# A graph network's second layer: block sums kept in SBUF, tiles divided at block borders, a carried maximum

## The edit

Layer 1 keeps one accumulator in SBUF, `acc`, with 264 words for each of the 49 blocks of 128 nodes. A tile whose edges lie in two blocks is taken once for each of them, so there are up to 832 tiles, in 52 groups; setup makes the list of tiles, their source rows, positions, flags and border keys. The maximum of a node is carried from tile to tile and from group to group; where it grows, the block's sums are scaled down. VectorE adds each tile's sums from PSUM into `acc`: twelve of a group's sixteen additions follow the four weight multiplications, four lie in the next group. TensorE turns the one-hot tiles, and ScalarE copies them out as the matrix for the sums. The stores of the parts, the scatter of scores in the node stage and the merge phase are gone; the output phase divides, adds and normalises from SBUF.

```diff
 # node stage, GpSimd
-            pipeline(pool, [(0, add_pair), (3, deviation), (2, mix), (6, scatter)])
+            pipeline(pool, [(0, add_pair), (3, deviation), (2, mix)])
 # layer 1, GpSimd
                 for t in range(GROUP):
-                    pool.wait_ge(agg_done, g * GROUP + (t + 1))
-                    pool.sem_inc(pool_waited, 1)
+                    if t % QUARTER == 0:
+                        pool.wait_ge(agg_done, g * GROUP + (t + QUARTER))
+                        pool.sem_inc(pool_waited, 1)
                     gather(r, t)
 # layer 1, TensorE
+                pe.wait_ge(scores_ready, g + 1)
+                nc.tensor.transpose(psE[:, 0:P], score..., K["ident"][:, :]).then_inc(scores_turned, 1)
+                if not last:
+                    turn_onehot(g + 1, 0)
+                pe.wait_ge(ends_ready, g + 1)
+                nc.tensor.matmul(psM[0:NH, ENDS:ENDS + 2 * GROUP], head_of[:, :], ends...).then_inc(ends_turned, 1)
+                if not last:
+                    turn_onehot(g + 1, 1)
+                pe.wait_ge(carries_ready, g + 1)
+                nc.tensor.matmul(psM[:, CARRY:CARRY + 2 * GROUP], head_to[:, :], carry...)
+                nc.tensor.matmul(psE[:, SHRINK:SHRINK + NH], ones[:, :], drops[:, :]).then_inc(carries_turned, 1)
+                if not last:
+                    dst_scores(g + 1)
+                pe.wait_ge(max_ready, g + 1)
+                nc.tensor.transpose(psM[:, 0:P], top[:, :], K["ident"][:, :]).then_inc(max_turned, 1)
+                pe.wait_ge(same_kept, g * 2 + 2)
                 for t in range(GROUP):
-                    if t >= 4:
-                        pe.wait_ge(part_ready, g * GROUP + (t - 3))
+                    if t >= 4 or not first:
+                        pe.wait_ge(acc_done, g * GROUP + (t - 3))
                     nc.tensor.matmul(psU[t % 4][:, 0:XW], same[r][:, t, :], feats[r][:, t, :])
 # layer 1, ScalarE
-                for t in range(GROUP):
-                    act.wait_ge(agg_done, g * GROUP + (t + 1))
-                    nc.scalar.copy(part[r][:, t, 0:XW], psU[t % 4][:, 0:XW]).then_inc(part_ready, 1)
-                    ...
+                    for half in range(2):
+                        keep_same(g + 1, 1 - r, half)
+                nc.scalar.activation(shrink[:, :], psE[:, SHRINK:SHRINK + NH], ACT.Exp).then_inc(shrink_ready, 1)
 # layer 1, VectorE
+            def add_sums(g, tiles, blocks):
+                for t in tiles:
+                    dve.wait_ge(agg_done, g * GROUP + (t + 1))
+                    if t or not isinstance(g, int) or g:
+                        dve.wait_ge(acc_done, g * GROUP + t)
+                    rows = flat(acc[:, bass.ds(blocks[t % PACK], 1), :])
+                    nc.vector.tensor_tensor(rows, rows, psU[t % 4][:, 0:XW], ALU.add).then_inc(acc_done, 1)
...
                 if not last:
-                    find_node(g + 1, (r + 1) % SETS, u + (r + 1) // SETS)
+                    find_node(g + 1, 1 - r)
...
-                segment_max(nc, c, turned[:, 0:P], turned[:, P:2 * P + 1], P, run).then_inc(max_ready, 1)
-                if not last:
-                    compare(g + 1, (r + 1) % SETS)
+                c.link(nc.vector.tensor_tensor_scan(run[:, :], flags[r][:, 0:P], psE[:, 0:P], LOW, ALU.add, ALU.max))
+                c.link(nc.vector.tensor_tensor_scan(local..., flags..., run..., LOW, ALU.add, ALU.max))
+                nc.vector.tensor_tensor(ends..., tile_of..., local..., ALU.mult).then_inc(ends_ready, 1)
+                if not first:
+                    blocks = tile_words(g - 1, 3)
+                    add_sums(g - 1, (12, 13), blocks)
+                    c.link(nc.vector.tensor_copy(forth[:, 0:1], forth[:, GROUP:GROUP + 1]))
+                dve.wait_ge(ends_turned, g + 1)
+                c.link(nc.vector.tensor_tensor_scan(forth..., anew[:, at], psM[0:NH, ...], forth[:, 0:1], ALU.add, ALU.max))
+                c.link(nc.vector.tensor_tensor_scan(back..., apart..., psM[0:NH, ...], LOW, ALU.add, ALU.max))
+                c.link(nc.vector.scalar_tensor_tensor(newmax[:, :], back..., lane0..., forth..., ALU.add, ALU.max))
+                nc.vector.tensor_tensor(carry[:, 0, :], ...)
+                nc.vector.tensor_tensor(carry[:, 1, 0:GROUP - 1], ...)
+                c.link(nc.vector.tensor_tensor(drop[:, :], forth[:, 0:1], newmax[:, :], ALU.subtract))
+                nc.vector.tensor_scalar(drops[:, :], K["ident"][0:NH, 0:NH], drop[:, 0:1], None, ALU.mult).then_inc(carries_ready, 1)
+                if not first:
+                    add_sums(g - 1, (14, 15), blocks)
+                dve.wait_ge(carries_turned, g + 1)
+                c.link(nc.vector.tensor_tensor(picked..., psM[:, CARRY:...], tile_of..., ALU.mult))
+                c.link(nc.vector.tensor_reduce(enter[:, :], picked[:, :, :], AX.X, ALU.add))
+                c.link(nc.vector.tensor_tensor_scan(run[:, :], flags[r][:, 0:P], local[:, :], enter[:, 0:1], ALU.add, ALU.max))
+                nc.vector.tensor_tensor_scan(top..., flags..., run..., enter[:, 1:2], ALU.add, ALU.max).then_inc(max_ready, 1)
+                blocks = tile_words(g, 0)
+                if not first:
+                    dve.wait_ge(shrink_ready, g + 1)
+                    c.link(nc.vector.tensor_scalar(factor[:, :], shrink[:, :], goes_on..., stays..., ALU.mult, ALU.add))
+                    rows = acc[:, bass.ds(blocks[0], 1), :]...
+                    c.link(nc.vector.tensor_tensor(rows, rows, factor..., ALU.mult))
...
-                for q in range(GROUP // 4):
+                for q in range(4):
                     ...
                     nc.vector.tensor_tensor(f3, f3, w3, ALU.mult).then_inc(weighted, 1)
+                for q in range(3):
+                    if q >= 1:
+                        blocks = tile_words(g, q)
+                    add_sums(g, range(q * QUARTER, (q + 1) * QUARTER), blocks)
 # the merge phase: left out whole (49 gathers of own rows, 98 matmuls, a store of T2)
 # output phase, after
+            for u in range(NI):                        # GpSimd, 7 units of 7 blocks
+                pool.wait_ge(divided, u + 1)
+                nc.gpsimd.tensor_tensor(y[u % 2][:, :, :], acc[:, u * UNR:(u + 1) * UNR, 0:H], x1[...], ALU.add).then_inc(summed, 1)
+                if u >= 1:
+                    deviation(u - 1)
+                nc.vector.tensor_tensor(f, f, den[:, at, :]..., ALU.mult).then_inc(divided, 1)   # VectorE, one for each unit
 # setup, at its end: the list of tiles
+            for c in range(XC):                        # XC = 8, 104 rows each
+                pool.indirect_dma_start(xrows[:, c, :], None, D["EX"], ...xtile_i[:, c:c + 1]...).then_inc(gathered, 16)
+            ... (some 45 short VectorE instructions ahead of it and behind it)
+            sp.dma_start(D["lo_rows"]..., xlo[:, :, :]).then_inc(x_out, 16)
+            sp.dma_start(D["flag_rows"]..., xrows[:, :, 0:P]).then_inc(x_out, 16)
+            sp.dma_start(D["keys"]..., xkeysT[:, :]).then_inc(x_out, 16)
```

More of the change, by code:

```diff
@@ L31 @@
 XW = H + NH
-PW = H + 2 * NH
+XT = 832
+XG = XT // GROUP
+XC = 8
+XQ = XT // XC
+BT = NB + 1
 EPS = 1e-5
@@ L42 @@
 assert NB == NG
+assert XT >= NT + NB - 1 and XT % (2 * GROUP) == 0 and XQ <= P and XQ % PACK == 0
 assert NB % UNR == 0 and NT % CH == 0
@@ L226, in setup_phase @@
         begin = m.sb("begin", [P, NB])
-        full = m.sb("full", [P, NB])
+        any_in = m.sb("any_in", [P, NB])
+        less = m.sb("less", [CQ, CH, BT])
+        first_tile = m.sb("first_tile", [BT, 1])
+        first_tile_i = m.sb("first_tile_i", [BT, 1], I32)
+        first_rows = m.sb("first_rows", [BT, P])
+        limit = m.sb("limit", [P, 1])
+        part_of = m.sb("part_of", [BT, 1])
+        spread = m.sb("spread", [BT, 2, BT])
+        whole = m.sb("whole", [P, BT])
+        begin_tile = m.sb("begin_tile", [P, BT])
+        begin_lane = m.sb("begin_lane", [P, BT])
+        crossed = [m.sb(f"crossed{i}", [P, NB]) for i in range(2)]
+        tiles_of = m.sb("tiles_of", [P, NB])
+        holds = m.sb("holds", [P, NB])
+        xnum_i = m.sb("xnum_i", [P, XC], I32)
+        xnum = m.sb("xnum", [P, XC])
+        xhot = m.sb("xhot", [XQ, XC, NB])
+        xblock = m.sb("xblock", [XQ, XC])
+        xtile = m.sb("xtile", [XQ, XC])
+        xtile_i = m.sb("xtile_i", [XQ, XC], I32)
+        xlow = m.sb("xlow", [XQ, XC])
+        xlo = m.sb("xlo", [XQ, XC, P], BF16)
+        xkeys = m.sb("xkeys", [XQ, 5, XC])
+        xkeysT = m.sb("xkeysT", [5 * XC, XQ])
         cross = m.sb("cross", [P, NB])
@@ L512, in _ @@
             pipeline(pe, [(0, turn_x), (1, project)])
+            pe.wait_ge(ask, 9)
+            nc.tensor.matmul(psR[:, 0:2 * BT], ones[0:BT, :], spread[:, :, :].rearrange("p n b -> p (n b)"),
+                             start=True, stop=True).then_inc(answer, 1)
+            pe.wait_ge(ask, 10)
+            for c in range(XC):
```

(160 more changed lines are left out.)

631 lines of the change are left out of this document (237 added, 394 removed).

## The program it belongs to

```python
# layer 0: msg = relu([h[src], h[dst], attr] @ W1.T + b1) @ W2.T + b2; agg = segment_sum(msg, src); GRU(agg, h)
x = _layernorm(x + layer0(x, edge_index, edge_attr))
# layer 1
s_u = x @ W_u.T + b_u                      # 6250 x 8
s_v = x @ W_v.T
e = s_u[src] + s_v[dst]
e = jnp.where(e >= 0, e, 0.2 * e)
m = jax.ops.segment_max(e, dst, num_segments=n_nodes)
e_exp = jnp.exp(e - m[dst])
denom = jax.ops.segment_sum(e_exp, dst, num_segments=n_nodes)
probs = e_exp / denom[dst]
msg = x.reshape(n_nodes, 32, 8)[src] * probs[:, None, :]
out = jax.ops.segment_sum(msg, dst, num_segments=n_nodes)
x = _layernorm(x + out)
```

## The kernel as it stood

| | |
|---|---|
| median of three runs | 4572.87 us |
| the profiled execution | 4565.92 us, span 4563.8 us |
| busy share of the span: PE, DVE, ACT, POOL | 67%, 40%, 27%, 76% |
| 3200 to 4300 us (layer 1): DVE, POOL, PE busy | 484.14, 845.96, 549.23 us of 1100 |
| the same stretch: granted TensorE clock, DMA | 0.68 of full speed, 206 GB/s |
| 4330 to 4564 us (the end): DVE, POOL busy | 93.54, 134.91 us of 234 |
| moved by DMA | 743.49 MB; 196 stores of 544 KB are `PT<-l_part` |

### Profiler output for the unedited kernel

The page is one execution under the profiler, slowest core; times in us unless marked ns, Lnnn a source line. Parts: engine busy times, 40 slices in busy tenths (PEclk is TensorE's granted clock), DMA queues, the critical chain, the costliest instruction groups (busy, mean ns, idle before and its releaser), DMA issues. The chain is left out here.

```text
span 4563.8 us, 63739 instructions
## 1 busy us (share of the span) xinstructions
PE 3065.1 (67%) x14137; PEld 1909.4 (42%) x14138; DVE 1817.0 (40%) x3829; ACT 1239.7 (27%) x4030; POOL 3458.6 (76%) x2982
## 2 busy tenths in 40 slices
PE   3667878777877777777888776785554554445536
PEld 2334444444444444444444444453333333333425
DVE  3543333333333333333333332786444444444416
ACT  0322222222222222222222222333333333333302
POOL 4248888888888888888888887798777777777755
PEclk8878888888888888888888888998766666676668
DMA  8787766766667776667666676665666666666653
GB/s 299 205 276 133 137 126 128 135 131 134 130 126 135 132 133 129 127 127 140 132 132 127 129 137 100 195 204 150 206 198 206 213 202 191 214 212 198 205 175 108
DMA packets 572820, 743.49 MB, mean 163 GB/s; under 512 B 184000, under 2 KB 467716, under 8 KB 568948
## 3 DMA queue, kind: packets, MB, share of 16 engines
q0 software_dynamic: 199136, 338.75, 39.1%
q1 hardware_dynamic: 351504, 363.52, 25.8%
q10 hardware_dynamic: 22148, 40.87, 2.9%
HBM read 441.65 MB, written 301.26 MB: 163 GB/s over the span
## 5 line engine op out<-in xcount | busy, mean ns | idle before, releaser
L814 POOL DMA_INDIRECT S<-l_msum,l_sink x784 | 1279.9, 1632 | 252.4 <-issue 213.5
L1316 POOL DMA_INDIRECT l_feats<-X_rows,l_gsrc x784 | 898.7, 1146 | 274.8 <-issue 205.9
L797 POOL DMA_INDIRECT l_ga<-A_rows,l_gsrc x784 | 788.2, 1005 | 259.3 <-issue 159.7
L887 PE MATMUL l_psU<-l_hid,l_same 128*128 128x257 f32 x1568 | 590.0, 462 | 526.0 <-ACT l_hid L923 524.8
L927 ACT COPY l_msum<-l_psU 128x257 f32<-128x257 f32 x784 | 293.2, 374 | 1880.3 <-POOLq L813 1493.8
L860 PE MATMUL l_psC<-l_table,l_onehot 128*128 x4728 | 729.1, 296 | 0.0
L853 PE MATMUL l_psC<-W1cT,l_attrT 64*128 64x256 f32 x1576 | 619.4, 477 | 11.2 <-DMA l_table<-B_rows 11.2
L1373 PE MATMUL l_psU<-l_feats,l_same 128*128 128x264 f32 x1568 | 478.6, 476 | 150.4 <-DVE l_feats L1472 150.2
L860 PEld LDWEIGHTS l_psC<-l_table,l_onehot 128*128 128x128 bf16 x4728 | 426.3, 104 | 366.1 <-issue 304.1
L887 PEld LDWEIGHTS l_psU<-l_hid,l_same 128*128 128x128 f32 x1568 | 268.9, 215 | 657.5 <-ACT l_hid L923 611.9
L1373 PEld LDWEIGHTS l_psU<-l_feats,l_same 128*128 128x128 f32 x1568 | 369.3, 241 | 244.5 <-DVE l_feats L1472 152.9
(11 more groups left out here) (305 smaller groups left out, 3571.1 us busy)
## 6 DMA issues: line engine op xcount, KB each, us to landing
PT<-l_part SPq DMA_DIRECT2D x196, 544.0 KB
l_srcb<-src_rows SPq DMA_DIRECT2D x99, 512.0 KB, 5.0
S<-su_zeros ACTq DMA_DIRECT2D x24, 1156.5 KB, 8.3
l_locb<-loc_rows SPq DMA_DIRECT2D x99, 256.0 KB, 5.8
nd_sums<-S SPq DMA_DIRECT2D x196, 128.5 KB, 2.2
l_attr<-in_edge_attr SPq DMA_DIRECT2D x98, 256.0 KB, 7.0
l_locb<-loc_rows SPq DMA_DIRECT2D x49, 512.0 KB
GH_rows<-l_hidden SPq DMA_DIRECT2D x49, 384.0 KB, 2.5
```

The lines of the kernel that those rows point to most:

```text
L797: pool.indirect_dma_start(ga[:, s, :], None, D["A"], bass.IndirectOffsetOnAxis(ap=gsrc[h][:, j % HALF:j % HALF + 1], axis=0)).then_inc(gat ...
L814: pool.indirect_dma_start(D[f"S{j % NTAB}"], bass.IndirectOffsetOnAxis(ap=sink[j // HALF][:, j % HALF:j % HALF + 1], axis=0), msum[:, j % ...
L887: nc.tensor.matmul(psU[j % 2][:, 0:UW], same[j // HALF][:, j % HALF, :], hid[:, j % RING, :], start=True, stop=True).then_inc(agg_done, 1)
L1316: pool.indirect_dma_start(feats[r][:, t, :], None, D["X1"], bass.IndirectOffsetOnAxis(ap=gsrc[r][:, t:t + 1], axis=0)).then_inc(gathered[r ...
```

## Measured

Change in run time: +7.5%.

The time after is 4911.46 us (median of 8 runs, 4906.58 to 4915.31), against 4566.2 us before (median of 8 runs, 4560.44 to 4580.67): 1.075 times as long, 95% interval 1.0735 to 1.0765. The profiled execution took 4913.03 us, its span 4911.3 us.

What follows compares the result with a forecast made beforehand. It took GpSimd's gathers and VectorE to stand about level in layer 1, near 22.5 to 23 us a group. 4573 + 22 (layer 1) - 122 (merge, output) - 20 (node stage) + 38 (setup) = 4491 us; predicted 4490, range 4390 to 4640 us.

Steps and rivals of the forecast that it cites:

- Before, GpSimd's gathers set the pace of layer 1: Layer 1 before the change: 784 gathers, busy plus idle 1173.5 us, 23.95 us for each of 49 groups.
- 19.8 us and stalls of some 2.5 us: Layer 1 after, GpSimd per group: 16 gathers at 1.24 us, plus stalls.
- VectorE needs about 22.5 us a group: Layer 1 after: scores, scans, sixteen additions, multiplications, scaling, small steps, block numbers and waits add to about 22.5 us.
- a link between additions: Layer 1, VectorE: sixteen additions from PSUM at 414 ns plus a link each, some 7.5 us a group.
- Block numbers and waits: Layer 1, VectorE: the sum's last term for one group, 3 us.
- 52 groups instead of 49: Layer 1: 52 groups at 23 us make 1196 us, 22 us more than before.
- Merge and output give 122 us back: After layer 1: 202 us of merge and output become about 80 us of output, 122 us saved.
- GpSimd's seven additions: New output phase: seven GpSimd additions of some 6 us, within its about 80 us.
- The node stage gives 20 us, since VectorE is nearly full there: Node stage: GpSimd loses scatters of 59.5 + 9.4 us, but nearly full VectorE limits the saving to 20 us.
- Setup costs 38 us: End of setup: a chain of small steps, eight gathers and three stores add 38 us.
- The strongest way to the other side: Layer 1: VectorE waits on TensorE and ScalarE, group 27 us, layer 230 us longer, time 4700 us; slower had chance 0.18.

## Review

### Why the prediction was wrong

The main cause: layer 1 passed from GpSimd's gathers, 23.95 us for a group of 16 tiles, to VectorE's serial chain at 30.80 us, of which VectorE computes only 17.6 us. The other 13.2 us are idle time between its instructions: steps of its sequencer, waits and a pause at the branch. That makes layer 1 437 us longer. It was shown by taking idle time away: in a kernel with the block of the sums fixed, so that all tiles are added to one block, and half of the next group's destination scores moved behind the turned maxima, the same additions, multiplications and scans took 4478 us instead of 4911 us, below the 4555 us of the kernel before (one run; it leaves out the choice of the block).

Point by point:

- *Before, GpSimd's gathers set the pace of layer 1.* Right: VectorE waited 617.9 us for rows. After, GpSimd waits 553.1 us for TensorE's sums. With the block fixed and half of the scores moved the gathers bind again, at 22.45 us a group, which is what the prediction had put for them (19.8 us and stalls of some 2.5 us).
- *VectorE needs about 22.5 us a group.* This step failed, in one term. The instructions, a link between additions included, were forecast at 19.3 us and measured 17.6 us. "Block numbers and waits" were put at 3 us and measured 13.2 us. Three things make up most of it:
  - About 6.1 us stand ahead of the sixteen additions. The block is known only at run time, so nearly each addition has an address step of 167 ns between its waits and its start, and each word of four block numbers is read in 306 ns and unpacked in 190 ns. With a fixed block, and so without steps and readings, this idle time was 1.37 us a group and the time 4564 us. I had priced the addition by a row whose address is static.
  - 2.9 us are a wait for TensorE, which works in order: it stands in the next group's sixteen destination scores, with 0.8 us of reading block numbers and computing addresses ahead of nearly every four, when the maxima are ready to be turned. Half of these scores moved behind the turning took the wait to 0.04 us and the time to 4760 us.
  - 2.6 us are half of a pause of 5.4 us at each branch back in VectorE's loop. Its body in the built program has 266 instructions; before, it had 46. With one wait for two additions the body has 250, the pause was 0.23 us and the time 4756 us; with 528, four groups to a branch, it came half as often and the time was 4837 us.
- *52 groups instead of 49.* Right in count; at 30.8 us they are 1602 us and not 1196 us.
- *Merge and output give 122 us back.* Right in the sum, 201.8 us became 83.3 us, though a part of it was off: GpSimd's seven additions took 29.3 us and not seven times 6 us.
- *The node stage gives 20 us, since VectorE is nearly full there.* It gave 4.4 us: VectorE is busy 261 of the last 317 us ahead of layer 1.
- *Setup costs 38 us.* It costs 22.6 us. Layer 0, whose code was not changed, was 10.6 us longer; no run asked why, and the kernel before alone varies by 20 us from run to run.
- *The strongest way to the other side, a chain through TensorE and ScalarE that makes a group 27 us.* The kind of thing was right, the size was not, and only some 3.3 us of the idle time are put down to that chain (2.9 us to TensorE's turning of the maxima, 0.4 us to ScalarE). Most lies inside VectorE's own instruction stream.

The prices are not a clean sum. Each was taken from a different kernel, and a shorter chain lengthens other waits: with the fixed block alone the wait for the maxima grew from 2.91 to 3.82 us. Put in the order of their times, the kernels give these steps from 4911 us down: 156 us with one wait for two additions, which takes the pause and sixteen waits away; about 117 us more with a fixed block whose numbers are still read, which takes the address steps away; 75 us more without the readings; and 85 us more with half of the scores behind the turned maxima.

The pause itself is seen in the rows of VectorE's sequencer (DVEq) in the changed kernel. VectorE's branch and the next two steps (ns, then start):

```profile
L1389 DVEq COMPARE_BRANCH  x1: 63/63/63, 4026.4 to 4026.4; - x1
...
L1389 DVEq FUSED_REGOPS  x1: 74/74/74, 4029.7 to 4029.7; - x1
```

```profile
L1544 DVEq FUSED_REGOPS  x1: 97/97/97, 4029.8 to 4029.8; - x1
L1544 DVE CAST l_gsrc<-srcX x1: 175/175/175, 4032.1 to 4032.1; 128x16 int32 x1
```

For 3.2 us behind the branch no row of the sequencer is there, then two short steps, then 2.2 us of nothing again. With the fixed block the first step follows 0.3 us behind the branch. The Trainium skill, "Runtime: NRT & Kernel Launch", section "Instruction fetch mechanics", says that most engines hold two blocks of 256 instructions, filled in order, and that a branch to a place outside them waits for a fetch. The trace agrees in kind: a pause in two pieces with 266 instructions, none with 250, 234 or 202. The DMA queues of the profile's pages bear it out (queue, kind: packets, MB, share of 16 engines), first the changed kernel, then four groups in the loop, then one wait for two additions:

```profile
q14 instruction: 138, 1.13, 0.1%
```

```profile
q14 instruction: 102, 0.84, 0.1%
```

```profile
q14 instruction: 23, 0.19, 0.0%
```

With half of the scores moved and the body still at 266 it is 138 again; all kernels without the pause, the one before among them, have 22 or 23. The 115 packets more are five for each of 23 branches back, so instructions are moved again at these branches. That the pause is the time of this transfer is argued from the two coming and going together. Where the border lies is open, and so is whether the length decides or the place: two steps run between the two pieces, as if a block ended just behind the start of the loop, and in the built programs each edit that shortened the body moved its start as well.

### What to carry to other kernels

When work moves to an engine that will be nearly full, count its instruction stream and not only its busy time: an address known only at run time cost an address step of 167 ns behind the waits here, each word read for it cost 306 ns again, and a sum of mean durations sees neither. Look in the sequencer's rows for what "issue" is made of, look at the packets of the instruction queue, and count the instructions in a loop's body, since a body of 266 paid 5.4 us at every branch where one of 250 paid 0.23 us. On an engine that works in order, put what another engine waits for ahead of what is only due in the next pass.

### What the runs showed of the hardware that was not expected

- A loop body on VectorE of 266 or 528 instructions pauses 4.9 to 6.0 us at the branch back; of 250, 234 or 202, 0.21 to 0.23 us in the mean. The queue of kind instruction moved 138 and 102 packets in the kernels with the pause, 22 or 23 in those without it.
- VectorE needs 306 ns to read a word from SBUF into a register and 190 ns for the step that unpacks it; the address step of an addition takes 167 ns. Dependent additions with a wait between them but a static address follow 0.53 us after each other (2.02 us for four, 0.43 us each), with a run-time address 0.70 to 0.76 us.
